# Four fused convolution layers: 4, 8 and 16 filler matmul calls instead of 3, 5 and 5

### What does this kernel compute?

```python
x = x + conv3x3_mixed_experts(group_norm(x))   # layer 0, kernel mixed per image by a softmax over 3 experts
x = x + conv3x3_circular(group_norm(x))        # layer 1
x = x + conv3x3_circular(group_norm(x))        # layer 2
x = x + conv_diagonal_5_taps(group_norm(x))    # layer 3
```

### What does the change do?

Three counts of filler calls are raised. Per image there are three calls of `moments` and one head, so an image has 3 x (4 + 8) + 16 = 52 filler calls instead of 3 x (3 + 5) + 5 = 29.

```diff
-IDLE_BEFORE, IDLE_BEHIND, IDLE_HEAD = 3, 5, 5
+IDLE_BEFORE, IDLE_BEHIND, IDLE_HEAD = 4, 8, 16
```

### What did one profiled run look like?

One profiled execution on the slowest core, in us unless ns is written; L12 is line 12 of the kernel. 1 busy time (PEld: TensorE's weight loads), 2 busy tenths in 40 slices (PEclk: granted clock), 3 DMA queues, 4 the chain that ended last, 5 costly groups with the idle time before them and its releaser, 6 DMA issues.

```text
span 3137.5 us, 122265 instructions
## 1 busy us (share of the span) xinstructions
PE 2887.7 (92%) x51934; PEld 1407.7 (45%) x51934; DVE 1487.1 (47%) x2696; ACT 1160.6 (37%) x1147; POOL 687.7 (22%) x2122
## 2 busy tenths in 40 slices
PE   0999989999799997999989999899988999889999
PEld 0355433555245553455425543355334655334544
DVE  5544445444445444554445544454534545345441
ACT  0443334434334333343434334343333433434335
POOL 2222212222122121221212212222122221212211
PEclk9999999999999999999999999999999999989999
DMA  8777498775877659777597785976768776777645
GB/s 272 209 195 192 159 344 216 195 201 169 333 200 205 195 187 330 194 202 217 206 300 192 186 232 212 290 192 183 218 246 273 191 189 194 302 230 191 174 129 217
DMA packets 115292, 687.24 MB, mean 219 GB/s; under 512 B 30976, under 2 KB 31616, under 8 KB 34048
## 3 DMA queue, kind: packets, MB, share of 16 engines
q0 software_dynamic: 56320, 339.54, 36.5%
q1 hardware_dynamic: 58368, 339.40, 35.4%
HBM read 136.95 MB, written 134.49 MB: 87 GB/s over the span
## 4 chain that ended last, share of the span: by engine, by line
PE 78%; DMA 13%; issue 3%; DVE 2%; ACT 2%; SPq 1%; POOL 1%; DVEq 0%; another core or an unknown queue 0%; ACTq 0%; POOLq 0%
PE psum L871 67%; DMA out<-image 9%; PE psum L900 9%; DMA image<-x 2%; DMA image<-image 2%; PE psum L981 1%; ACT image L547 1%; DVE stats L656 1%; ACT image L523 1%; SPq L279 1%; PE psum L917 0%; SPq L263 0%; PE psum L990 0%; SPq L261 0%; PE psum L962 0%
## 5 line engine op out<-in xcount | busy, mean ns | idle before, releaser
L871 PE MATMUL psum<-image,square_w 64*32 64x512 f32 x40960 | 2226.0, 591 | 21.4 <-DMA image<-image 14.4
L871 PEld LDWEIGHTS psum<-image,square_w 64*32 64x32 f32 x40960 | 1092.7, 106 | 1125.9 <-issue 1060.9
L531 ACT ACTIVATE image<-psum,square_offset 128x1024 f32<-128x1024 f32 x720 | 803.1, 1116 | 1431.5 <-PE psum L871 1285.8
L643 DVE BATCH_NORM_STATS2 stats<-image 128x6 f32<-128x512 f32 x720 | 499.4, 694 | 1040.2 <-ACT image L531 1023.2
L900 PE MATMUL psum<-image,diagonal_w 64*32 64x512 f32 x8192 | 480.7, 608 | 84.4 <-ACT image L547 76.3
L412 POOL DMA_DIRECT2D image<-image x360 | 178.5, 496 | 1502.8 <-PE psum L871 828.2
L644 DVE BATCH_NORM_STATS2 stats<-image 128x6 f32<-128x512 f32 x720 | 487.0, 676 | 0.0
L626 DVE BATCH_NORM_STATS2 raw_stats<-image 128x6 f32<-128x512 f32 x512 | 315.2, 680 | 327.0 <-DMA image<-x 314.5
L547 ACT ACTIVATE image<-psum,offset 128x1024 f32<-128x1024 f32 x232 | 250.6, 1111 | 355.6 <-DMA out<-image 143.3
L900 PEld LDWEIGHTS psum<-image,diagonal_w 64*32 64x32 f32 x8192 | 168.2, 108 | 378.1 <-issue 230.2
L414 POOL DMA_DIRECT2D image<-image x360 | 177.3, 492 | 20.3 <-issue 18.1
(11 more groups left out here) (90 smaller groups left out, 559.0 us busy)
## 6 DMA issues: line engine op xcount, KB each, us to landing
image<-image SPq DMA_DIRECT2D x752, 259.0 KB, 5.2
image<-image POOLq DMA_DIRECT2D x744, 259.0 KB, 5.2
image<-x POOLq DMA_DIRECT2D x128, 1036.0 KB, 11.9
out<-image SPq DMA_DIRECT2D x128, 1024.0 KB, 12.3
image<-image POOLq DMA_DIRECT2D x16, 194.2 KB, 4.0
image<-image SPq DMA_DIRECT2D x16, 194.2 KB, 5.4
image<-image POOLq DMA_DIRECT2D x32, 64.8 KB, 4.5
image<-image SPq DMA_DIRECT2D x16, 64.8 KB, 6.1
```

The lines of the kernel that those rows point to most:

```text
L531: nc.scalar.activation(image[:, u, 2 * m:2 * m + 2, at:at + W], psum[:, n % 4, :, :], ACT.Identity, bias=square_offset[:, :], scale=1.0).t ...
L643: nc.vector.bn_stats(stats[:, u, 2 * m, :], image[:, u, 2 * m, at:at + W])
L871: last = nc.tensor.matmul(psum[Q * cg:Q * cg + Q, n % 4, h, :], *p[t], start=(t == 0), stop=(t == taps(layer) - 1), tile_position=(SIDE * ...
```

### How long did it take before?

| | value |
|---|---|
| median of 3 runs | 3119.8 us (3113.96 to 3139.58) |
| profiled execution, its time | 3139.58 us |
| its span | 3137.5 us |
| TensorE matmul busy | 2887.7 us, 92% |
| VectorE / ScalarE / GpSimd busy | 47% / 37% / 22% |
| mean granted TensorE clock | 0.983 of full speed |
| filler, line 981 | 464 records, 144.5 us busy |

### What happened to the run time?

Change in run time: +1.4%.

| | before | after |
|---|---|---|
| median | 3119.59 us (3113.96 to 3139.58, 4 runs) | 3167.12 us (3161.77 to 3170.12, 4 runs) |
| after / before | | 1.0135, 95% interval 1.0094 to 1.0176 |
| span of the profiled execution | 3137.5 us | 3168.6 us |
| TensorE matmul busy | 2887.7 us | 2956.3 us |
| filler, line 981 | 464 records, 144.5 us | 832 records, 235.1 us |

The change cost 47.5 us, 1.35% by the ratio; the interval of the ratio is 29 to 55 us.

What follows compares the result with a forecast made beforehand. The prediction took TensorE as the engine everything waits for where the change acts. It added 28 us behind the moments and 20 us in the head, 0 ahead of the moments: 48 us, 3168 us, range 3147 to 3186.

Steps and rivals of the forecast that it cites:

- The call ahead of the moments: Ahead of the moments: a fourth call of about 0.5 us fits in 0.98 us of TensorE idle time, price 0.
- The three calls behind the moments: At layer changes: 1.5 us more, losing about 1.3 us at each square change and 0.9 at the diagonal, 28 us.
- The eleven calls in the head: In the head: 11 x 0.5 = 5.5 us, eight times, 44 us, of which some 20 us remain.
- the 44 us: Head fillers' full price; weight waits hide about 7 us, line 871's row-copy waits of 14.4 us as much again.
- The fillers of the head: In the head: ten records take 5.15 us at 1.2 GHz; the added calls should run mostly at 2.4 GHz.
- No low clock: In the matmuls: no stretch shows a low clock long enough to repay the added fillers.
- The way to a result within 1%: Layer 3 and head delays vanish where stores and loads pace; only 21 us stay, 3141 us; within 1%: 0.14.
- the sum of 48 us: Whole program: 28 us behind the moments plus 20 us in the head, giving 3168 us.

### Why was the prediction right?

The main cause is that the added fillers outlast the wait they are meant to fill. TensorE executes in order, each call holds it for 0.49 us at the full clock (1.46 us more for three calls, from 2.67 to 4.13 us), and behind the moments and in the head the next layer's weights are ready before the last filler is done, by 6.1 us in the first head after the change. Three kernels with one count raised show it: five to eight calls behind the moments cost 22 us (16 to 29), five to sixteen in the head cost 21 us (15 to 28), three to four ahead of the moments 2 us (-3 to 7). Their sum, before rounding, is 46 us; the whole change cost 47.5 us in the medians.

The stretches below come from the traces: two of the unchanged kernel (the first, with a span of 3137.5 us, is the one that the prediction was read from; the second has 3122.6 us) and one after the change. Point by point:

- The call ahead of the moments was said to be hidden by 0.98 us of idle time. Right: the idle time of the second moments matmul fell from 23.0 to 11.5 us over the program, and the call alone moved the time by nothing clear.
- The three calls behind the moments were priced at 1.3 us at a square layer and 0.9 us at the diagonal one, 28 us in all. The mechanism was right and the term too large. Between the burst and the next layer the distance grew by 1.19 and 0.78 us, which is 25 us over 24 places. From moments to moments layers 1 and 2 grew by 9.6 and 6.1 us, and from moments to logits layer 3 by 5.0 us, 21 us against the second trace. The idle 0.20 us was rightly subtracted, but the last record of a burst overlaps the first matmuls of the layer by 0.07 us, so that 1.46 - 0.20 = 1.26 came out as 1.19. Layer 2 gives another part back, since single images took up to 117.93 us in it in the second trace and none more than 117.72 after, while the shortest took 116.37 and 117.54 us.
- The eleven calls in the head were priced at 44 us, of which some 20 us were to remain. The bursts of the eight heads grew from 39.1 us in the first trace and 40.5 us in the second to 83.1 us. Against the second trace 19.6 + 4.2 = 23.8 us remained, 19.6 in the seven heads that another image follows and 4.2 behind the last one. With the head alone raised it was 21 us by the ratio. The term was right within what is uncertain.
- Of the 44 us, 21 were expected to vanish, 7 us in the waits for the weights and 14 us in those for row copies. That was read off the first trace, whose execution took 20 us more than the median. Against the second trace 3.1 us of waits for the weights went (7.0 us in all, of which 3.9 belong to the start of the program). From the logits to the first matmul of line 962 the seven heads grew from 41.3 to 76.3 us, by 35.0, and from there to the next moments, which is layer 0, they shrank from 617.2 to 601.8 us, by 15.4: the later layer 0 starts, the more of its row copies have landed. Its waits for row copies fell from 9.9 to 1.0 us; the other 6.5 us are not laid at a single wait. So some 18 us were hidden, most of them in the places that were named.
- The fillers of the head start at the lower level of the clock (1.2 GHz) and soon run at 2.4 GHz, as was expected. The windows of the first head after the change (us, busy times, PEclk is the granted clock):

```profile
core 0: us, PE busy (x) PEld busy (x) DVE busy (x) ACT busy (x) POOL busy (x), PEclk, DMA share, GB/s
455.30:460.30 5.00, 5.00 (x12) 3.57 (x13) 2.95 (x10) 0.39 (x2) 0.00 (x0) 0.50 1.00 365
460.30:466.30 6.00, 6.00 (x47) 4.47 (x45) 0.00 (x0) 0.00 (x0) 0.00 (x0) 0.94 0.40 162
466.30:475.00 8.70, 8.70 (x181) 3.79 (x178) 2.89 (x6) 2.73 (x3) 1.35 (x4) 1.00 0.17 36
```

  The same head of the unchanged kernel, in its second trace:

```profile
450.00:455.60 5.60, 5.60 (x39) 3.70 (x44) 2.95 (x10) 1.46 (x4) 0.00 (x0) 0.50 1.02 370
455.60:471.00 15.40, 15.40 (x300) 4.60 (x295) 6.27 (x12) 5.58 (x5) 3.63 (x10) 0.99 0.56 181
```

  With five calls the clock is already up almost as soon as layer 0 starts (0.99 from 455.60 on), and in this trace layer 0 ran at the lower level for 0.6 us in all, so eleven more calls had almost nothing to gain. The Trainium skill, page "TensorE: Matmul & The Clock Gate", section "What's actually happening", names the two levels, 1.2 GHz for an idle and 2.4 GHz for a busy array, and calls activity what releases the throttle; by that rule the trace agrees, 0.50 and then 1.00.
- No low clock was said to be long enough to repay the fillers. That holds for the total, but the first trace has some low clock in layer 0: 17.4 us behind three of the seven heads. In each of them the clock fell in or just behind a wait of TensorE of 3.4 to 4.6 us. In the seventh it was a wait for a row copy (a row of the timeline, then two windows as above):

```profile
2786.17 69.96 PE L871 MATMUL psum<-image,square_w 64*32 64x512 f32 x1248 [4.62 <-DMA image<-image]
...
2785.00:2791.60 6.60, 5.43 (x56) 1.78 (x64) 0.00 (x0) 0.00 (x0) 0.00 (x0) 0.50 1.00 218
2791.80:2800.00 8.20, 8.20 (x160) 2.79 (x152) 3.86 (x6) 3.65 (x4) 1.30 (x4) 1.00 0.76 190
```

  After the change, and with the head alone raised, layer 0 ran at the full clock behind all seven heads. At half speed 17.4 us cost at most 8.7 us, an estimate from these rows. So the longer burst can give back a few us in an execution with long waits, and next to nothing in one like the second trace.
- The way to a result within 1%, in which the delays at layer 3 and in the head vanish, did not come: the head alone cost 21 us. What layer 3 adds to the end stays open. Layer 3 itself grew, from 646.4 to 650.8 us in four traces with five calls behind the moments to 656.9 and 655.5 us in two with eight. But with the fillers behind the moments alone, layer 3, the head and layer 0 together took 1308.8 us, against 1309.0 in the second trace of the unchanged kernel, whose two traces differ by 15.8 us there.
- That the sum of 48 us met the 47.5 us so closely is luck. The measured cost is known to 29 to 55 us, and the terms missed by a few us in opposite directions: 28 us for the fillers behind the moments, where 22 us were measured, and some 20 us for the head, where 21 to 24 us were.

The price of a call can be set beside the Trainium skill: the page "FP8 and Floating Point Precision", section "TensorE Precision Notes", says that true FP32 takes 4 passes through the array. An estimate from that page for 288 columns at 2.4 GHz is 4 x 288 / 2.4 = 480 ns, and the trace has 0.49 us, as two records.

### What carries over to other kernels?

A filler is free only while it ends ahead of what the engine waits for next. Read the bracket of the first instruction behind it: here 0.98 us was room for one call and 0.20 us for none. Where the bracket is empty every further call delays that instruction in full, once for each pass through the loop. How much of the delay reaches the end depends on the waits further on: in the head about half did, since layer 0 then waited less for its row copies. Where the clock is back up by the time the real work starts, as in the head here, more fillers buy next to nothing. And before a hidden share is read from one profiled execution, its time should be set against the median of the runs: here it was 20 us above, and against a second trace with a span 14.9 us shorter it had lost 15.5 us in one kind of stretch, the head with the layer 0 behind it.

### What did the runs show of the hardware?

- One stretch of a program on a single core can vary a lot inside one execution: from the logits to the next moments the same instructions took 91.17 to 96.97 us in the second trace of the kernel before. With eleven more fillers they took 96.39 to 98.10 us after the change. The longer burst evened out what the DMA left uneven: the least of these distances grew by 5.2 us and the largest by 1.1 us, and the layer 0 in them took 85.67 to 86.90 us instead of 85.71 to 91.05 us.
- The clock does not rise at one fixed filler of the head: in the first trace of the kernel before, the ten records took 5.15 us in five heads, and 4.51, 4.36 and 4.44 us in three, in which part of the burst ran at the full clock; with the call ahead alone, the ten records behind the last image took 2.67 us, all at the full clock.
- A wait in the middle of dense matmuls can cost twice. In the first trace TensorE waited 4.62 us for a row copy, until 2786.17 us, and the granted clock stood at 0.50 from 2785.00 to 2791.60 us. So the first matmuls behind the wait ran at half speed.
